# A weight ring of three 512 KB tiles in place of six 256 KB tiles

**Trace summary.** The page is one execution under the profiler, slowest core; times in us unless marked ns, Lnnn a source line. Parts: engine busy times, 40 slices in busy tenths (PEclk is TensorE's granted clock), DMA queues, the critical chain, the costliest instruction groups (busy, mean ns, idle before and its releaser), DMA issues.

```text
span 1111.1 us, 14743 instructions; the slowest of 8 cores (1102.0 to 1111.1 us)
## 1 busy us (share of the span) xinstructions
PE 929.0 (84%) x4746; PEld 380.8 (34%) x4836; DVE 514.2 (46%) x609; ACT 608.2 (55%) x456; POOL 383.1 (34%) x373
## 2 busy tenths in 40 slices
PE   2899768666859999698879898997989989999980
PEld 1434324222313333233323333332334434444430
DVE  0277555426678744146484222445434144631234
ACT  0699659837739998487867776665672100011000
POOL 1000107878880078878810160003002503024004
PEclk9999889878869999799989999998999999999995
DMA  9969987789569476776501133311111452224201
GB/s 145 204 159 244 250 198 176 199 252 256 146 133 284 119 189 180 189 180 167 125 23 49 39 123 114 95 39 39 38 57 48 152 162 75 79 66 140 76 19 76
DMA packets 55081, 147.44 MB, mean 133 GB/s; under 512 B 6624, under 2 KB 14816, under 8 KB 52960
## 3 DMA queue, kind: packets, MB, share of 16 engines
q1 hardware_dynamic: 43344, 119.22, 36.7%
q0 software_dynamic: 11664, 27.27, 13.0%
HBM read 141.22 MB, written 18.87 MB: 144 GB/s over the span
## 4 chain that ended last, share of the span: by engine, by line
PE 49%; DMA 16%; POOL 12%; DVE 10%; issue 7%; ACT 5%; POOLq 0%; DVEq 0%; SPq 0%; ACTq 0%
PE gps L576 17%; PE gps L562 13%; DMA qin<-w1P 6%; PE pvO L642 4%; PE spsP L616 4%; PE pvD L648 3%; DMA xb<-xP 3%; PE gps L534 3%; POOL qout L431 3%; POOL qld L427 2%; POOL qld L428 2%; DMA w1q<-qout 2%; PE gps L551 2%; ACT Pst L710 2%; ACT Tst L696 2%
## 5 line engine op out<-in xcount | busy, mean ns | idle before, releaser
L696 ACT ACTIVATE Tst<-spsP 128x1024 f32<-128x1024 f32 x288 | 281.3, 1023 | 169.8 <-PE spsP L616 87.1
L710 ACT ACTIVATE Pst<-Tst,cm 128x3072 bf16<-128x3072 f32 x96 | 274.0, 2854 | 13.0 <-PE pvD L648 0.9
L576 PE MATMUL gps<-hT,ring 128*128 128x512 bf16 x999 | 232.5, 388 | 17.0 <-DMA ring<-w2q 9.8
L562 PE MATMUL gps<-QT,ring 128*128 128x512 bf16 x1000 | 231.3, 385 | 14.3 <-DVE QT L815 6.5
L576 PEld LDWEIGHTS gps<-hT,ring 128*128 128x128 fp8e4 x1024 | 98.6, 99 | 147.0 <-issue 39.6
L562 PEld LDWEIGHTS gps<-QT,ring 128*128 128x128 fp8e4 x1024 | 97.5, 98 | 144.2 <-issue 36.1
L616 PE MATMUL spsP<-QT,KT 64*128 64x512 bf16 x576 | 103.6, 392 | 36.4 <-ACT Tst L696 33.7
L642 PE MATMUL pvO<-Pst,Vv 128*64 128x512 bf16 x576 | 119.9, 408 | 15.8 <-DVE QT L733 15.4
L827 DVE TENSOR_SCALAR hT<-gps,b_sb 128x512 bf16<-128x512 f32 x76 | 56.3, 747 | 163.0 <-PE gps L562 162.6
L648 PE MATMUL pvD<-Pst,vrep 128*64 128x512 bf16 x576 | 118.2, 402 | 0.0
L685 ACT ACTIVATE hT<-gps,b_sb 128x512 bf16<-128x512 f32 x52 | 35.6, 685 | 134.2 <-PE gps L562 134.2
(11 more groups left out here) (72 smaller groups left out, 739.8 us busy)
## 6 DMA issues: line engine op xcount, KB each, us to landing
qin<-w1P SPq DMA_DIRECT2D x32, 512.0 KB, 11.7
qin<-w2P SPq DMA_DIRECT2D x32, 512.0 KB, 6.4
qld<-w1P SPq DMA_DIRECT2D x32, 512.0 KB, 5.3
ring<-w1q SPq DMA_DIRECT2D x64, 256.0 KB, 2.7
qld<-w2P SPq DMA_DIRECT2D x32, 512.0 KB, 4.8
ring<-w2q SPq DMA_DIRECT2D x64, 256.0 KB, 2.8
ring<-wob SPq DMA_DIRECT2D x32, 256.0 KB, 6.3
xb<-xP POOLq DMA_DIRECT2D x6, 1024.0 KB, 22.0
```

The source lines that it names most:

```text
L562: mm = tensor.matmul(out[:, :], weight(tile, (fc % 2) * 8 + dc), QT_r[:, k, dc, :], start=(dc == 0), stop=(dc == DCH - 1))
L576: mm = tensor.matmul(out[:, :], weight(tile, fc % 16), hT[:, fc * 512:(fc + 1) * 512], start=(fc == 0), stop=(fc == NFC - 1))
L696: scalar.activation(Tst[:, (T % 3) * 1024:(T % 3 + 1) * 1024], spsP[T % 2][:, :], AF.Tanh, scale=1.0 / 240.0).then_inc(sem["tanh"], 1)
L710: scalar.activation(Pst[c % 2][:, :], Tst[:, :], AF.Exp, bias=cm30[:, :], scale=30.0).then_inc(sem["expd"], 1)
```

**Starting point.**

| | us |
|---|---|
| median of 3 executions | 1109.84 (1109.21 to 1117.05) |
| the profiled execution's own time | 1112.63 |
| its span, slowest core | 1111.1 (cores 1102.0 to 1111.1) |
| TensorE busy | 929.0 (84%) |
| ScalarE busy | 608.2 (55%) |
| VectorE busy | 514.2 (46%) |
| GpSimd busy | 383.1 (34%) |
| TensorE waits for ring loads of wob | 18.0, in 2 waits |
| TensorE waits for ring loads of w2q | 9.8, in 2 waits |
| 256 KB ring load, issue to landing, w1q / w2q / wob (median) | 2.7 / 2.8 / 6.3 |

**Task.**

```python
scores = SOFTCAP * jnp.tanh((q @ k.T) * SCALE / SOFTCAP)     # 16 heads, 4 KV heads
scores = jnp.where((j <= i) & (j > i - WINDOW), scores, NEG) # WINDOW = 1024
o = softmax(scores) @ v
x = _layernorm(x + o @ Wo.T)

gamma = jnp.mean(jnp.abs(W))                                 # of each of W1, W2
Wq = jnp.clip(jnp.round(W / (gamma + EPS)), -1.0, 1.0)
h = relu(x @ Wq1.T + b1)                                     # 1024 -> 4096
x = _layernorm(x + h @ Wq2.T + b2)                           # 4096 -> 1024
```

**Modification.** A tile of the ring grows from 256 KB (two feed-forward items, or one item of wo) to 512 KB (four, or two), and the ring goes from six buffers to three, so that it takes the same space. The HBM buffers are laid out by the larger tiles. A tile of block 0's feed-forward weights waits for four quantized pieces, where it waited for two, and the key by which its load is sorted follows: the planned slot in which the tile three (was six) before it is used up, and for block 0's quantized weights not ahead of the slot after its last piece.

```diff
-NRING = 6
+NRING = 3
...
             if kind == "wo":
-                key = ("wo", k, j)
+                key = ("wo", k, j // 2)
             elif kind == "f1":
-                key = ("f1", k, j // 2)
+                key = ("f1", k, j // 4)
             elif kind == "f2":
-                key = ("f2", k, j // 2)
+                key = ("f2", k, j // 4)
...
         key = at[TILE_LAST[m - NRING]] if m >= NRING else free
         if k == 0 and kind != "wo":
-            key = max(key, QUANT_AT[(0 if kind == "f1" else 32) + 2 * t + 1] + 1)
+            key = max(key, QUANT_AT[(0 if kind == "f1" else 32) + 4 * t + 3] + 1)
...
-    wob = nc.dram_tensor("wob", [DCH, 128, DCH * 128], BF16).ap()
-    w1q = nc.dram_tensor("w1q", [16, 128, 2048], FP8).ap()
-    w2q = nc.dram_tensor("w2q", [16, 128, 2048], FP8).ap()
+    wob = nc.dram_tensor("wob", [DCH // 2, 128, 2 * DCH * 128], BF16).ap()
+    w1q = nc.dram_tensor("w1q", [8, 128, 4096], FP8).ap()
+    w2q = nc.dram_tensor("w2q", [8, 128, 4096], FP8).ap()
...
-        ring = [sb(f"ring{i}", [128, 1024], BF16) for i in range(NRING)]
+        ring = [sb(f"ring{i}", [128, 2048], BF16) for i in range(NRING)]
...
-                    item = t if kind == "f1" else 16 + t
+                    item = t if kind == "f1" else 8 + t
                     if k == 0:
-                        for n in (2 * item, 2 * item + 1):
+                        for n in range(4 * item, 4 * item + 4):
                             sync.wait_ge(sem[f"qout{n % NQO}"], 16 * (n // NQO + 1))
...
-                gpsimd.dma_start(wob[hc], woP[hc]).then_inc(sem["wos"], 16)
+                gpsimd.dma_start(wob[hc // 2][:, (hc % 2) * 1024:(hc % 2 + 1) * 1024], woP[hc]).then_inc(sem["wos"], 16)
...
-                dst = (w1q if i < 32 else w2q)[(i % 32) // 2][:, (i % 2) * 1024:(i % 2 + 1) * 1024]
+                dst = (w1q if i < 32 else w2q)[(i % 32) // 4][:, (i % 4) * 1024:(i % 4 + 1) * 1024]
```

More of the change, by code:

```diff
@@ L230 @@
         "score", "tanh", "expd", "pv", "normd", "g", "ga", "gd",
[1 row of a table removed]
+        "w0", "w1", "w2", "xl0", "xl1",
         "cast1", "cast2", "var", "sqd", "rs1", "rs2", "x2b", "gch", "ln2o", "ln2v", "ost0", "ost1", "ost3")
@@ L527, in wo @@
             def wo(k, hc):
-                tile_in(("wo", k, hc))
+                tile_in(("wo", k, hc // 2))
                 if hc == 0:
                     tensor.wait_ge(sem["normd"], 8 * (k + 1))
-                w = ring[TILES[("wo", k, hc)] % NRING]
+                w = ring[TILES[("wo", k, hc // 2)] % NRING][:, (hc % 2) * 1024:(hc % 2 + 1) * 1024]
                 out = bank(("wo", k, hc))
@@ L555, in ffn1 @@
             def ffn1(k, fc):
-                tile = ("f1", k, fc // 2)
+                tile = ("f1", k, fc // 4)
                 tile_in(tile)
@@ L561, in ffn1 @@
                         tensor.wait_ge(sem["x2b"], DCH * k + dc + 1)
-                    mm = tensor.matmul(out[:, :], weight(tile, (fc % 2) * 8 + dc), QT_r[:, k, dc, :],
+                    mm = tensor.matmul(out[:, :], weight(tile, (fc % 4) * 8 + dc), QT_r[:, k, dc, :],
                                        start=(dc == 0), stop=(dc == DCH - 1))
@@ L567, in ffn2 @@
                 dc, q = divmod(j, 4)
-                tile = ("f2", k, j // 2)
+                tile = ("f2", k, j // 4)
                 tile_in(tile)
@@ L575, in ffn2 @@
                     fc = q * 8 + i
-                    mm = tensor.matmul(out[:, :], weight(tile, fc % 16),
+                    mm = tensor.matmul(out[:, :], weight(tile, fc),
                                        hT[:, fc * 512:(fc + 1) * 512],
```

**Effect.** New time over old: 1.0155, so slower.

| | before | after |
|---|---|---|
| median of the compared executions, us | 1111.05 (four) | 1129.78 (three) |
| ratio after / before, 95% interval | | 1.0155 (1.0087 to 1.0223) |
| profiled execution, us | 1112.63 | 1124.91 |
| its span, slowest core, us | 1111.1 | 1123.4 |
| spans of the cores, median of eight, us | 1104.95 | 1118.1 |

The kernel became slower by 1.6%, about 17 us by the ratio (10 to 25). Executions in which four cores were granted a lower TensorE clock than the others (one of the four after, at 1214.38 us) are left out of every median and ratio in this document.

A forecast was written before the change was run, and what follows sets the result against it. The prediction took the order of SyncE's queue to bound the kernel where the change acts, while GpSimd quantizes W2. It summed 1110 + 14 + 2, less 2 for later gaps, to 1124 us, range 1111 to 1137.

The forecast's parts named there:

- late W2 tiles: Block 0's second feed-forward matmul: weight tiles loaded later in SyncE's queue make TensorE 14 us late in all.
- a larger tile of Wo: First output projection's last tile: its 8.29 us transfer on the chain doubles in size, adding about 2 us, an estimate.
- later gaps: Behind the late items: 2 us taken off the sum for gaps later in the kernel.
- SyncE's program order binds here: Block 0's second feed-forward matmul: a ring load behind a load for quantization starts only when GpSimd has moved on.
- its first two items: Items 4 and 5 of block 0's second feed-forward matmul: served near 466 instead of 450.9, 15 us late.
- its other two: Same W2 tile: the old wait before 465.48 gives back about 6 of the 15 us; 9 us late.
- items 8 to 11: Same matmul: their tile lands near 496, where TensorE had begun them at 482.30; 14 us late in all.
- the delay stays: Behind block 0's late W2 items: TensorE is dense there, so the 14 us are not won back.
- The strongest way to the other side: Same stretch: TensorE's ScalarE and VectorE waits swallow nearly all the delay, about 1112 us; within 1% was given 0.22.
- the main term: Block 0's second feed-forward matmul: 14 us added for weight tiles that come late.
- The two smaller terms: Plus 2 us for the first output projection's larger last tile, less 2 us for gaps later in the kernel.

**Why the prediction was right.**

**The cause.** The kernel became slower because the larger tiles' loads stand later in SyncE's queue, behind loads that wait for GpSimd's quantization. The loss lies in one stretch, from the first matmul of block 0's second feed-forward product (weights W2) to the first matmul of block 1's first one: there TensorE's waits for ring loads rose from 10.05 to 22.3 us, and the stretch from 157.5 to 170.8 us (medians of the cores). With the old 256 KB tiles and ring of six put into the new queue order, and nothing else changed, the stretch took 168.95 us and the kernel 1122.85 us: the order alone makes 11.5 of the 13.3 us, and 1.8 are left for the larger tiles themselves. With the new 512 KB tiles in a ring of three and their loads placed up to three slots earlier, the stretch took 142.75 us and the kernel 1103.2 us, less than before the change. The old tiles with the same early loads took 138.05 and 1097.64 us, so that with early loads the larger tiles cost 4.7 us of the stretch.

Why the order got worse is in the sort key. A load's key is the planned slot in which its buffer is used up. Items 4 and 5 of W2 had a tile with key 49, and items 6 and 7 one with key 51; the tile that now holds all four has key 51. Items 8 and 9 went from 52 to 55. GpSimd needed 4.9 us for a piece (484.56 to 489.47 on the chain) and ran later than the plan (the load with key 51 was issued at 461.79 us, when TensorE had already passed slot 52), so that two or three slots in the list were some 15 to 22 us on the clock (a planned slot holds one and a half pieces). The buffer itself had been free for 23.2 us when the load of W2's second tile was issued.

**Point by point.** The forecast was the time before, 1110 us, plus 14 us for late W2 tiles and 2 us for a larger tile of Wo, less 2 us for later gaps. Times inside the stretch are those of the slowest core.

- That SyncE's program order binds here: right. The second W2 tile was forecast to be issued at 459.4 and to serve TensorE at 466, which on the clock of the kernel before is 39.2 us behind the start of the stretch; it was issued at 461.79 and served at 468.09, 39.1 us behind it. So its first two items came 14.9 us later than before (forecast 15) and its other two, which began 46.9 us behind the start where they had begun 38.7, 8.2 us later (forecast 9).
- That items 8 to 11 come 14 us late: nearly right. They began 68.1 us behind the start of the stretch (497.10 - 429.00), where the kernel before had 55.5 (482.23 - 426.75): 12.6 us late.
- That the delay stays, because TensorE is dense behind it: right. From the end of the stretch to the end of the kernel the cores took 524.4 us before and 524.2 after. The 2 us taken off for later gaps were not found.
- That the output projection's last tile of block 0 adds 2 us because it doubles in size: wrong. Its transfer on the chain took 7.24 us where the smaller one had taken 8.29, TensorE's waits for Wo ahead of the stretch were 18.0 us in both kernels, and the stretch began at 422.8 us in the median of the cores, 424.0 before.
- Not foreseen: a third stall, 6.92 us for Wo's second tile. It should have cost nothing of its own: the next load, W2's second tile, hung on GpSimd and not on TensorE, which would have waited for it in place of the other. This is read from the queue; no run took the stall away by itself.
- The strongest way to the other side, other waits of the same stretch swallowing the delay at 1112 us: it did not happen. ScalarE's and VectorE's waits in it were 13.5 us before and 12.5 after on the slowest core, while those for ring loads rose by 13.5.

The mechanism and the main term held: 14 us forecast, 13.3 measured in the stretch. The two smaller terms were both wrong, and as they were 2 us each with opposite signs they cancelled, which is luck. The median after was 1129.78 us, 5.8 above the forecast; that the profiled execution took 1124.91 is chance, since the one before it is compared with took 1112.63 and not 1110. The ratio of the timed executions gives 17 us, with an interval of 10 to 25 that holds the 14 us.

The Trainium skill, on the page "DMA: Bandwidth & Descriptors", section "Anatomy of one DMA — SWDGE (gpsimd) path", which is about DMAs issued by GpSimd, says of DMA engines in general that they do not wait on semaphores and that such a wait happens at the issuing sequencer ahead of dispatch. This case's trace agrees for SyncE: the load for the free buffer was issued only after 23.2 us, and 6.3 us later TensorE started.

**What to carry to other kernels.**

When one engine issues all loads in order, and some of them wait for a slow producer, the place of a load in that order can matter more than the size of its buffer: here three planned slots earlier were worth 28 us of a stretch (170.8 to 142.75 us) with the same tiles. In this program larger tiles in a shallower ring move every load to the slot in which the last item of an older, larger tile is used, so look at the list after such a change and compare the time at which a buffer comes free with the time at which its load is issued. The same edit made the kernel with small tiles faster as well (1097.64 us against 1109.1), so a tuned plan whose producer runs late can be worth shifting before anything is resized.

**What the runs showed of the hardware that was not expected.**

Twice the bytes took little longer to land. The issues of the ring loads after the change (KB each, median us from issue to landing):

```profile
ring<-w1q SPq DMA_DIRECT2D x32, 512.0 KB, 3.3
ring<-w2q SPq DMA_DIRECT2D x32, 512.0 KB, 3.6
ring<-wob SPq DMA_DIRECT2D x16, 512.0 KB, 5.4
```

With 256 KB they had taken 2.7, 2.8 and 6.3 us. Where in the span a load ran made a larger difference than its size: from 395 to 500 us, with a DMA share of 0.7, the loads of w2q took 5.6 us at the median with 256 KB and 5.9 with 512 KB, while from 620 to 720 us, with a share of 0.3, those of 256 KB took 2.6. The Trainium skill, on the same page and in the same section, gives 2.0 us plus the bytes over 436 thousand per us as a fit for DMAs issued by GpSimd, which makes an estimated 0.6 us for the added 256 KB; SyncE's loads of w1q and w2q show 0.6 and 0.8.

TensorE's granted clock was lower where its stalls were longer. From 424 to 500 us it was 0.91 to 0.96 of 2.4 GHz before (cores 0, 2, 4 and 6), 0.82 to 0.87 after (the same cores), and 0.98 to 1.00 in the two kernels whose loads were placed up to three slots earlier. On the slowest core of each of these two, large tiles first:

```profile
424.00:500.00 76.00, 74.79 (x415) 29.43 (x422) 36.65 (x42) 66.75 (x47) 61.14 (x63) 1.00 0.72 193
424.00:500.00 76.00, 72.51 (x404) 28.10 (x402) 40.29 (x47) 66.80 (x46) 61.18 (x62) 0.99 0.69 188
```

The stretch fell by more than the waits for ring loads: with small tiles and early loads from 157.5 to 138.05 us, with 10.05 us of these waits gone. TensorE's waits of every kind fell from 23.65 to 8.8 us, as those for ScalarE and VectorE went from 13.4 to 8.1. That leaves 4.6 us that are no waits. The higher clock fits them, but its part was not measured by itself.
